# Routing a mixture of experts chunk by chunk into fixed expert regions, with weighted output rows stored per token and choice

## The edit

Every expert gets a fixed region of `slots_x` that could hold all tokens (8 x 16 tiles, and 7 more), so a row's place is its expert's region plus its rank and needs no count over all tokens. Choice, ranks and the two scatters are done for each of the four chunks of 512 tokens, beside the attention tiles; the last chunk's ranks and scatter lie beside the first expert tiles. The first nine tiles of the list (`S1`) are ones that two chunks fill for certain; the rest of the list is made later. A row is scattered as it is before the norm, with its scale, its shift, its token number, its first expert and the difference of its two logits behind it (518 elements for 512); ScalarE normalises each slot tile after its load. The gate of each row is worked out per slot tile and applied when the output is copied from PSUM; the bias of the expert is a thirteenth matmul. GpSimd scatters each output tile into `y_rows`, a row for each token and choice, and plain loads bring them back: the tiles of the first two chunks are summed beside the last expert tiles, the other eight behind them. The expert weights are split on GpSimd, one 128 x 512 piece per attention round; the high parts are stored to HBM and loaded back beside the attention tiles. The last `divide_outputs` stands ahead of `add_bias_o` of the last chunk.

```diff
     NS = 2 * T // P + E - 1
...
+    PADS = E - 1
+    NX = E * NKT + PADS
+    FILL = 5
...
+    TOK, FIRST, DIFF, RSTD, NMR, W = D, D + 1, D + 2, D + 4, D + 5, D + 6
...
+    EARLY_C = 2
+    S1 = 2 * EARLY_C * TT - E + 1
...
+    S_EARLY = 2 * EARLY_C * TT + E - 1
...
         @block.gpsimd
...
+            def split_weights(q, i):
+
+                e, k, half = q // KD, q % KD, q % 2
+                pool.wait_ge(wc_dma, 16 * (2 + e + 1))
+                pool.wait_ge(o_dma, 16 * REP * i)
+                pool.tensor_copy(o_hl[:, half, :], we_raw[:, e, k, :]).then_inc(eh_ready, 1)
+                pool.wait_ge(eh_ready, q + 1)
+                pool.tensor_tensor(we_lo[:, e, k, :], we_raw[:, e, k, :], o_hl[:, half, :].bitcast(F32),
+                                   ALU.subtract).then_inc(elo_ready, 1)
+                pool.dma_start(we_his[e, k], o_hl[:, half, :].bitcast(F32)).then_inc(eh_dma, 16)
...
+            def fill_rows(z):
+
+                n = min(FILL, NX - z)
+                if z > 0:
+                    pool.wait_ge(fill_dma, 16 * (z // FILL))
+                pool.dma_start(slots_x[z * P:(z + n) * P, :].rearrange("(n p) d -> p n d", p=P),
+                               pad_row[:, :].unsqueeze(1).to_broadcast([P, n, W])).then_inc(fill_dma, 16)
...
                 divide_outputs(i)
+                if FILL * (i - 1) < NX:
+                    fill_rows(FILL * (i - 1))
                 if i < N - 1:
                     shift_lo(i + 1)
...
+                if i == 1:
+                    split_weights(0, i)
+                split_weights(i, i)
...
             residual(NC - 1)
+            divide_outputs(N)
             add_bias_o(NC - 1)
-            divide_outputs(N)
...
+            def place_outputs(s):
+                pool.wait_ge(meta_read, s + 1)
+                pool.wait_ge(y_evac, SR + s + 1)
+                pool.indirect_dma_start(y_rows, bass.IndirectOffsetOnAxis(ap=tok_i[:, s % TRING, :], axis=0),
+                                        ys[:, s % SR, :], None, bounds_check=2 * T - 1,
+                                        oob_is_err=False).then_inc(y_dma[s % SR], 16)
...
+            for c in range(NC - 1):
+                pool.wait_ge(slots_ready, c + 1)
+                for t in range(TT):
+                    scatter(c * TT + t)
+            pool.wait_ge(slots_ready, NC)
+            for t in range(TT):
+                place_outputs(t)
+                scatter((NC - 1) * TT + t)
+            for s in range(TT, NS):
+                place_outputs(s)
...
         @block.sync
...
+            for s in range(S1, NS):
+                load_slots(s)
+                n = s - FIRST_BACK
+                if n == 0:
+                    for b in range(SR):
+                        sp.wait_ge(y_dma[b], landed(b, S_EARLY))
+                if 0 <= n < N_EARLY:
+                    bring_back(n)
+                if 0 <= n - 3:
+                    store_tile(n - 3)
...
+            for n in range(N_EARLY, NKT - 1):
+                bring_back(n)
+            store_tile(N_EARLY)
+            bring_back(NKT - 1)
+            for n in range(N_EARLY + 1, NKT):
+                store_tile(n)
...
         @block.scalar
...
+            def slot_step(s):
+                last = isinstance(s, int) and s >= NS - 2
+                if not last and s != S1 - 2:
+                    normalise_slots(later(s, 2))
+                if s != NS - 1:
+                    transposed_hi(later(s, 1))
+                    difference_exp(later(s, 1))
+                output_evac(s)
...
         @block.tensor
...
+                pe.matmul(bank[:, b, :], bias_row[:, b2:b2 + 1].to_broadcast([BROWS, P]), be_hl, start=True, stop=False)
...
+                if s == 1:
+                    ranks(NC - 1)
...
         @block.vector
...
+            for n in range(NKT):
+                residual_add(n)
+                statistics(n)
+                if n == 0:
                     reciprocal_sums(N)
...
+                scaling(n)
+                if n >= 7 and n % TT == 3:
+                    choose_experts(n // TT - 1)
+                if n >= 9 and n % TT == 1:
+                    place_rows(n // TT - 2)
...
+                if n == TT * EARLY_C + 6:
+                    full_tiles()
...
+            def slot_step(s):
+                if s != NS - 1:
+                    if s > 0:
+                        dve.wait_ge(y_full, s)
+                    choose_bias(s + 1)
+                    transposed_lo(s + 1)
+                    row_gates(s + 1)
+
+            place_rows(NC - 2)
+            choose_experts(NC - 1)
+            dve.wait_ge(list_ready, 1)
...
+            for s in range(NS):
+                slot_step(s)
+                if s == 1:
+                    place_rows(NC - 1)
+                if 2 <= s < 6:
+                    other_tiles(s - 2)
+                if s == 6:
+                    dve.wait_ge(list_ready, 2)
+                if 0 <= s - FIRST_ADD < N_EARLY:
+                    add_rows(s - FIRST_ADD)
+            for n in range(N_EARLY, NKT):
+                add_rows(n)
```

More of the change, by code:

```diff
@@ L86, in sb, with in_turn @@
             return ctx.enter_context(nc.sbuf_tensor(name, shape, dt))
+        def in_turn(*turns):
+            made = []
+            for turn in turns:
+                with ExitStack() as stack:
+                    made.append([stack.enter_context(nc.sbuf_tensor(name, shape, dt)) for name, shape, dt in turn])
+            return made
         def sem(name):
@@ L124, in preln_attention_moe @@
         rec_b = sb("rec_b", [P, CH])
-        o_hl = sb("o_hl", [P, 2, CH], F32R)
-        gates = sb("gates", [P, NKT, E])
-        g_w = sb("g_w", [P, 2, NKT, 1])
-        slot_i = sb("slot_i", [P, 2, NKT], U32)
[L129 to L140, removed]
+        quarters = sb("quarters", [P, 32])
@@ L142, in preln_attention_moe @@
+        be_raw = bo_sb[0:BROWS, :]
+        (shift, negated_sb), = in_turn([("shift", [REP * TT, 2, P], F32R), ("negated", [REP * TT, P], F32)])
+        xg1 = sb("xg1", [P, D])
+        negated = negated_sb[:, :]
         (xT, parts, qf), = in_turn(
@@ L191, in preln_attention_moe, with key_slot @@
         lgT = o_acc
-        quarters = gates[:, 4:8, :].rearrange("p n e -> p (n e)")
         at_hl = ((at_hi0, at_lo0), (at_hi1, at_lo1))
+        v_flat = v_cur[:, :, :].rearrange("p n e -> p (n e)")
+        xg = [pad_row[:, 0:CH], xg1[:, :]]
+        xgT = [v_flat.rearrange("p (k s) -> p k s", k=KD), rec_b[:, :].rearrange("p (k s) -> p k s", k=KD)]
+        fin = [(v_flat, pad_row[:, 0:D]), (rec_b[:, :], bo_sb[:, :]), (o_acc[:, :], scratch)]
+        fin += [(xs[:, 0, 0:D], xs[:, 1, 0:D]), (xs[:, 2, 0:D], xs[:, 3, 0:D]),
+                (ys[:, 0, :], ys[:, 1, :]), (ys[:, 2, :], ys[:, 3, :])]
+        FIN = 3
+        N_EARLY = EARLY_C * TT
+        fin_place = [n % FIN for n in range(N_EARLY + FIN)] + [3, 4, 5, 6] + [N_EARLY % FIN]
+        assert len(fin_place) == NKT
+        def key_slot(g):
+            return (g + 1) % KSLOTS
         xn = arena_p[:, 0:2048].rearrange("p (n d) -> p n d", d=D)
@@ L306, in preln_attention_moe, with number, lap, later @@
         B_MAX = ring_bank(("maxima", 0))
+        HEAD, UNROLL = S1 + 1, TRING
+        LAPS = (NS - HEAD) // UNROLL
+        REST = HEAD + LAPS * UNROLL
+        def number(s):
+            return s if isinstance(s, int) else HEAD + s[0] * UNROLL + s[1]
+        def lap(s):
+            return s // SR if isinstance(s, int) else s[0] * (UNROLL // SR) + (HEAD + s[1]) // SR
+        def later(s, d):
+            return s + d if isinstance(s, int) else (s[0], s[1] + d)
+        def ring(s, size=SR):
+            return (s if isinstance(s, int) else HEAD + s[1]) % size
+        def first_pass(s):
+            return isinstance(s, int) and s < SR
+        def landed(b, slots):
+            return 16 * len(range(b, slots, SR))
+        def fin_count(n):
+            return 32 * fin_place[:n + 1].count(fin_place[n])
+        def fin_before(n):
+            earlier = [q for q in range(n) if fin_place[q] == fin_place[n]]
+            return earlier[-1] + 1 if earlier else 0
         block = ctx.enter_context(nc.Block())
@@ L421, in _ @@
                 divide_outputs(i)
+                if FILL * (i - 1) < NX:
+                    fill_rows(FILL * (i - 1))
                 if i < N - 1:
                     shift_lo(i + 1)
[L424 to L432, removed]
+                if i == 1:
+                    split_weights(0, i)
+                split_weights(i, i)
+                if i % KD == KD // 2 and i // KD + 1 < E:
+                    load_expert(i // KD + 1)
                 if i >= N - NC + 1:
@@ L564, in _ @@
-            for b in range(SR):
-                load_slots(b, b)
-            with sp.Fori(0, (NS - SR) // SR) as m:
-                for b in range(SR):
-                    wait_first(xt_full, m * SR + b + 1)
-                    load_slots((m + 1) * SR + b, b)
-                    store_slots(m * SR + b, b)
```

(190 more changed lines are left out.)

584 lines of the change are left out of this document (297 added, 287 removed).

## What the kernel has to compute

```python
x = x + attention(layernorm(x))                 # Wq, Wk, Wv, Wo with biases
xf = layernorm(x).reshape(2048, 512)
gate_logits = xf @ gate_w.T                     # 2048 x 8
top_vals, top_idx = jax.lax.top_k(gate_logits, 2)
w = jax.nn.softmax(top_vals, axis=-1)
y_all = jnp.einsum('td,eod->teo', xf, expert_w) + expert_b[None, :, :]
y_sel = jnp.take_along_axis(y_all, top_idx[:, :, None], axis=1)
x = x + jnp.sum(y_sel * w[:, :, None], axis=1)
```

## Where the time went without the edit

| | |
|---|---|
| time, median of 3 runs | 1787.57 us (1787.31 to 1788.14) |
| the profiled execution | 1788.04 us, span 1786.3 us |
| mean granted TensorE clock | 0.963 of full speed |
| PE busy | 1645.1 us (92%) |
| DVE busy | 1414.1 us (79%) |
| ACT busy | 1258.1 us (70%) |
| POOL busy | 487.9 us (27%) |
| HBM read, written | 82.61 MB, 52.17 MB |

### Profiler output for the unedited kernel

One profiled execution on the slowest core, in us unless ns is written; L12 is line 12 of the kernel. 1 busy time (PEld: TensorE's weight loads), 2 busy tenths in 40 slices (PEclk: granted clock), 3 DMA queues, 4 the chain that ended last, 5 costly groups with the idle time before them and its releaser, 6 DMA issues.

```text
span 1786.3 us, 38023 instructions
## 1 busy us (share of the span) xinstructions
PE 1645.1 (92%) x13766; PEld 792.8 (44%) x13767; DVE 1414.1 (79%) x1401; ACT 1258.1 (70%) x2348; POOL 487.9 (27%) x730
## 2 busy tenths in 40 slices
PE   6999999999999999999999999999999979569970
PEld 3533444444444444444444444444444446328850
DVE  4388999999999999999999999999999226452224
ACT  2227888888888888888888888888888943213320
POOL 3121222322233222223223232222223450150016
PEclk9999999999999999999999999999999989669995
DMA  6434332422321232124122221211211431144547
GB/s 200 104 103 112 68 66 55 85 40 40 59 67 41 46 77 58 42 54 85 41 40 43 59 35 29 53 29 32 42 37 35 132 104 54 48 170 159 164 139 249
DMA packets 74539, 138.15 MB, mean 77 GB/s; under 512 B 19320, under 2 KB 23432, under 8 KB 73648
## 3 DMA queue, kind: packets, MB, share of 16 engines
q1 hardware_dynamic: 47216, 80.51, 19.0%
q0 software_dynamic: 25616, 54.21, 11.0%
q10 hardware_dynamic: 1584, 1.57, 0.3%
HBM read 82.61 MB, written 52.17 MB: 75 GB/s over the span
## 4 chain that ended last, share of the span: by engine, by line
PE 88%; POOL 4%; issue 2%; DMA 2%; ACT 2%; DVE 1%; SPq 0%; POOLq 0%; ACTq 0%; DVEq 0%
PE bank L828 33%; PE bank L789 24%; PE bank L818 15%; PE bank L914 8%; PE bank L759 4%; POOL slots_x L445 2%; ACT o_acc L639 1%; PE bank L976 1%; POOL xs L454 1%; POOL ys L454 1%; PE bank L780 1%; DMA x_all<-in_L_attn_x 1%; PE bank L926 1%; DMA arena_p<-in_L_attn_bv 0%; PE bank L799 0%
## 5 line engine op out<-in xcount | busy, mean ns | idle before, releaser
L1086 DVE TENSOR_REDUCE max_kc<-bank 128x1 f32<-128x1024 f32 x1024 | 1243.3, 1222 | 65.0 <-PE bank L789 48.0
L662 ACT ACTIVATE arena_p<-bank 128x512 f32<-128x512 f32 x2048 | 1110.4, 595 | 159.3 <-PE bank L818 120.5
L828 PE MATMUL bank<-arena_p,v_cur 128*32 128x256 f32 x8192 | 653.5, 391 | 10.5 <-ACT o_acc L639 10.5
L789 PE MATMUL bank<-k_st,q_st 48*128 48x512 f32 x2048 | 510.2, 496 | 0.8 <-ACT qf L609 0.8
L818 PE MATMUL bank<-q_st,k_st 50*128 50x512 f32 x2048 | 441.8, 405 | 0.8 <-ACT arena_p L662 0.8
L789 PEld LDWEIGHTS bank<-k_st,q_st 48*128 48x128 f32 x2048 | 190.5, 183 | 428.3 <-issue 398.7
L818 PEld LDWEIGHTS bank<-q_st,k_st 50*128 50x128 f32 x2048 | 294.5, 185 | 33.0 <-ACT arena_p L662 22.1
L828 PEld LDWEIGHTS bank<-arena_p,v_cur 128*32 128x32 f32 x8192 | 162.4, 108 | 296.9 <-issue 153.6
L380 POOL DMA_DIRECT2D sums<-o_acc x128 | 63.9, 505 | 331.8 <-ACT o_acc L639 328.9
L1203 DVE TENSOR_TENSOR x2T_lo<-bank,x2T_hi 128x512 fp32r<-128x512 f32 x39 | 27.0, 692 | 104.8 <-ACT x2T_hi L673 104.8
L759 PE MATMUL bank<-xT,arena_p 128*128 128x512 f32 x160 | 86.0, 652 | 5.3 <-DMA arena_p<-in_L_attn_bv 3.2
(11 more groups left out here) (151 smaller groups left out, 910.6 us busy)
## 6 DMA issues: line engine op xcount, KB each, us to landing
q_st<-q_parts SPq DMA_DIRECT2D x192, 128.0 KB, 4.6
slots_x<-be_sb POOLq DMA_DIRECT2D x39, 256.0 KB, 2.4
xs<-slots_x SPq DMA_DIRECT2D x39, 256.0 KB, 2.7
slots_y<-ys SPq DMA_DIRECT2D x39, 256.0 KB, 2.0
q_parts<-parts SPq DMA_DIRECT2D x16, 512.0 KB, 2.9
we_raw<-in_L_ffn_expert_w POOLq DMA_DIRECT2D x8, 1024.0 KB, 6.0
at_parts<-o_hl POOLq DMA_DIRECT2D x128, 64.0 KB, 2.2
k_st<-k_parts SPq DMA_DIRECT2D x48, 128.0 KB, 4.3
```

The lines of the kernel that those rows point to most:

```text
L662: act.activation(probs[:, u % PRING, :], bank[:, ring_bank(("score", u)), :], ACT.Exp, scale=SCALE).then_inc(p_ready, 1)
L789: return pe.matmul(bank[:, 2 + 2 * (m % 2) + q, :], q_st[r:r + CROW, j % SLOTS, h, qt * P:(qt + 1) * P], k_st[r:r + CROW, j // NC % KSLOTS ...
L828: mm = pe.matmul(bank[32 * h:32 * h + 32, 6, half], v_cur[:, kt, :], probs[:, (REP * kt + h) % PRING, half], start=(kt == 0 and part == 0) ...
L1086: dve.reduce_max(max_kc[:, m:m + 1], bank[:, 2 + 2 * (m % 2):4 + 2 * (m % 2), :].rearrange("p a s -> p (a s)"), AX.X).then_inc(m_done, 1)
```

## A guess before measuring

TensorE was taken to bound the kernel until the attention loop ends at about 1446 us and again during the 39 expert tiles. 1787.6 - 68 + 15 - 28 = 1706.6 us, taken as 1705, range 1686 to 1730.

## On the chip

The kernel now needs 3.7% less time.

The kernel after takes 1719.22 us (median, 1716.22 to 1722.20) against 1787.44 us before: a ratio of 0.9625, 95% interval 0.9598 to 0.9653, so 68 us faster. The profiled execution took 1722.2 us, its span is 1720.4 us.

A forecast was written before the change was run, and what follows sets the result against it.

The forecast's parts named there:

- the price of the expert tiles: Expert tiles: a thirteenth matmul at 0.23 us each adds 9 us for 39, plus 6 us allowed; loss 15 us.
- The start: Before the expert tiles: only the last chunk's choice stays ahead; first expert product at about 1536 us, 68 us gained.
- the tail: Behind the last product: one scatter, sixteen plain loads, additions and eight tiles' stores take 29 us for 57, gain 28.
- The last division: Ahead of routing: no longer behind residual load and bias (7.03 + 5.04 us); part of those 12 us comes back.
- The wait for the last chunk: Expert tiles: the last chunk's tiles wait for its scatter; 6 us allowed for this and VectorE's work together.
- VectorE beside the tiles: Expert tiles: VectorE also gets row gates and eight early additions; 6 us allowed together with the last chunk's wait.
- The attention loop: Attention loop, ending at about 1446 us: should not move; GpSimd's splits fit beside it and TensorE sets its pace.
- The danger that I had named: Attention loop: splits, stores, larger fills hold up GpSimd's chain, 3.5 us a round, 112 us; end about 1817; slower 0.03.

The follow-up runs named there:

- the later profile of the same kernel: The changed kernel as it is, measured again beside the kernel before: 1722.64 us, ratio 0.9631.

## Looking back

### Why the prediction was right, and which of its steps was wrong

Forecast was 1705 us, between 1686 and 1730, and faster with a chance of 0.96; measured were 1719.22 us, a ratio of 0.9625 (0.9598 to 0.9653). The direction and the range held; the middle was 14 us too fast. The one term that failed is the price of the expert tiles, 15 us for the 32.4 that they lost. The start gained 3.5 us less than forecast, and the tail 5.8 us more, so part of the miss was covered by luck.

**The main cause of the gain** is that routing overlaps the work around it. With everything else as in the new kernel, but the last chunk's ranks, the whole list and all 32 scatters put behind the attention tiles and ahead of the first expert tile, the kernel took 1774.05 us and its first expert product started at 1593.5 us of the span instead of 1539.3: 54.2 of the 64.5 us that this start gained on the old kernel (1603.8). The other 10 are what that kernel keeps: the choices and ranks of the first three chunks beside the attention tiles, the earlier last division, the weights split on GpSimd; how they share it was not measured. The second gain is the tail, 57.3 us before and 23.5 after.

**The start of the expert tiles.** I said that only the last chunk's choice stays ahead of them, and put the first product at 1536 us: 68 us gained. It was 1539.3, 64.5 gained. Two numbers of the reading were wrong. I took 1561.7 us for the end of choice and ranks in the old kernel, but eight scatters had been issued by then, the first at 1550.7. And I took 1518.6 us for the end of its last attention tile, but the timeline of TensorE has the last one end at 1523.1:

```profile
1522.09 1.07 PE L914 MATMUL bank<-wo_lo,at_hi 128*128 128x512 f32 x4
```

In the new kernel it ends at 1516.0, and what follows takes 23.3 us: VectorE first finishes the list of full tiles (until 1521.4), then come the last residual, the choice of the third chunk, the last logits and the choice of the last chunk, each choice a chain of twelve dependent operations of 0.2 us that start 0.33 us apart.

**The last division.** I said that part of the 12 us gained by not waiting for the residual load and bias is lost again. With the division put back behind them the kernel took 1727.41 us, against 1722.64 measured beside it: 4.8 us. Most of the rest was lost where the 2 KB transfers of the sums now run beside loads of 1 MB: they take 8.40 us to land, instead of 1.49 with the division put back and 4.92 in the old kernel.

**The expert tiles, the step that failed.** I priced the bias matmul, the thirteenth of each tile, like one of the twelve, 0.23 us, and allowed 6 us for VectorE and for the wait for the last chunk: 15 us lost. It was 32.4 us (125.2 us before, 157.6 after). The tiles come 3.84 us apart instead of 3.19, and nearly all of the 0.65 us belongs to the bias matmul: without it, the biases left out, the tiles came 3.21 us apart and the kernel took 1699.53 us. More than half of its cost is not its columns but its rows. It has 40 rows between matmuls of 128, and at each change of rows the weight load starts only with its own matmul instead of under the one before. With the same matmul padded by zeros to 128 rows it took 0.23 us, the tiles came 3.45 us apart, and the kernel took 1708.63 us, 11 to 14 us less. The Trainium skill, page "TensorEngine Tiling (Array Packing)", section "Key Properties", says that a change of the tiling mode drains TensorE. These traces agree with it, with 0.2 us for each of the two changes in a tile, if 40 rows and 128 rows are two such modes, which no trace shows by itself. Of the 32.4 us, 25 are 39 x 0.65; of the other 7, 5 are one stall with the slow tile behind it, 1.3 the last chunk's ranks between the second and third tile, and 1 a first tile at a low clock (5.42 us for its twelve matmuls, 4.25 in the old kernel).

**The wait for the last chunk.** I expected the tiles to wait for the last chunk's scatter. TensorE stands for 2.1 us ahead of the transposes of the tenth tile. The windows of the new kernel around it (stretch, length, busy time of PE, PEld, DVE, ACT and POOL with instructions, granted clock, share of the DMA engines, GB/s) show the granted clock fall to 0.57, near the 1.2 GHz level:

```profile
1568.00:1573.00 5.00, 4.94 (x22) 3.42 (x20) 3.04 (x19) 1.29 (x4) 2.87 (x3) 1.00 0.61 187
1573.00:1578.00 5.00, 2.99 (x9) 2.02 (x10) 0.86 (x4) 2.86 (x5) 0.98 (x1) 0.74 0.87 286
1578.00:1583.00 5.00, 5.00 (x16) 3.61 (x14) 0.82 (x7) 1.07 (x2) 0.00 (x0) 0.57 0.21 62
```

The twelve matmuls after it took 5.42 us instead of 2.98. Both together are 5 us, close to the 6 allowed. The scatter of the last chunk is to blame for little of it here: the tenth tile's normalisation stands behind the eighth tile's output on ScalarE, which is done at 1573.7, and its load landed at 1574.1, 0.4 us later (0.8 in the later profile of the same kernel). Where the tiles came faster it counted for more: the load landed 1.2 us after ScalarE was free with the bias matmul padded to 128 rows, 1.5 us without it.

**VectorE beside the tiles.** I feared that row gates and early additions might set the pace. They did not: with both still there and the bias matmul gone, the tiles came 3.21 us apart, against 3.19 in the old kernel. At that faster pace one tile waited 1.5 us for VectorE; in the new kernel none did.

**The tail.** Forecast 29 us, measured 23.5. Its parts were right: the last scatter landed in 2.10 us, and from 1705 us on bytes bound it, with the DMA engines busy for 0.91 to 1.04 of the time at 350 to 375 GB/s. With all 16 tiles summed behind the last product the tail was 38.6 us, at 377 GB/s, and the kernel took 1737.30 us. I had put the transfers too slow; the best rate in the windows of the tail that I had read was 278 GB/s, reached by gathers of which one at a time was issued.

**The attention loop.** Forecast not to move, and it did not: 1328.27 us of TensorE work in the 1340 us up to 1400, against 1328.44, with 74 us more of GpSimd work and 80 GB/s of traffic instead of 54. The danger that I had named, GpSimd's chain to the next round's shift held up by the weight splits for 112 us in all, did not come.

### What to carry to other kernels

A phase that needs a count over all data (ranks, offsets, lists) can be made to need only what is there already, by fixed regions and a list of what is certain; the gain is the overlap, not the cheaper count, so ask first what else can run then. A small matmul between large ones can cost more by having fewer rows than its neighbours than by its columns (here 0.4 us against 0.23): pad it with zero rows to theirs, and read the weight loads to see whether they again start ahead of their matmuls. In a tail bound by bytes, count the bytes, and move them ahead where TensorE sets the pace.

### What the runs showed of the hardware that was not expected

- A matmul of 40 rows and 512 columns between matmuls of 128 rows takes 0.43 us, the same with 128 rows 0.23 us; with the weight load of its successor the change of rows costs 0.4 us a tile.
- A transfer of 2 KB from SBUF to SBUF landed 1.49 us after the last of four was issued when the large load had ended, 4.92 us after it beside two loads of 1 MB, and 8.40 us after it beside three.
- In the run without the bias matmul 213 GB/s of transfers, GpSimd busy for 26.5 of 87 us and VectorE for 49.6 left the tiles 3.21 us apart; in the kernel before it was 158 GB/s, no GpSimd work and 24.9 of 116 us of VectorE, and the tiles came 3.19 us apart.
- In the attention tiles of the kernel after, the gate matmuls of 128 rows and 32 columns show the same sign as the 40-row matmul: their weight load starts with them (both at 1512.21), and that of the transposes behind them too (both at 1512.57). What it costs there was not measured.
